# A decoder kernel on 8 cores: cross attention with transposed scores, four banks for scores, and one order of work per engine

**Profiler page.** One profiled execution on the slowest core, in us unless ns is written; L12 is line 12 of the kernel. 1 busy time (PEld: TensorE's weight loads), 2 busy tenths in 40 slices (PEclk: granted clock), 3 DMA queues, 4 the chain that ended last, 5 costly groups with the idle time before them and its releaser, 6 DMA issues.

```text
span 255.6 us, 4323 instructions; the slowest of 8 cores (251.2 to 255.6 us)
## 1 busy us (share of the span) xinstructions
PE 215.6 (84%) x1448; PEld 145.3 (57%) x1448; DVE 174.2 (68%) x450; ACT 120.5 (47%) x289; POOL 68.4 (27%) x91
## 2 busy tenths in 40 slices
PE   8489997898999899888898899989898899683662
PEld 8134454465645458767786789878574355351131
DVE  0296465685668862684488665797898857769983
ACT  2045444347665574676323253334345465644450
POOL 3044017216201000501473033465317300012111
PEclk9999997999999999999999999999999979979555
DMA  5689999200040019300000000000005000000001
GB/s 97 185 188 320 329 277 319 95 0 0 3 164 0 4 67 268 162 0 3 0 1 4 0 0 3 0 3 0 0 0 190 0 0 3 0 0 3 1 0 41
DMA packets 9365, 17.43 MB, mean 68 GB/s; under 512 B 4256, under 2 KB 6560, under 8 KB 8320
## 3 DMA queue, kind: packets, MB, share of 16 engines
q1 hardware_dynamic: 9344, 17.16, 22.4%
HBM read 16.89 MB, written 0.26 MB: 67 GB/s over the span
## 4 chain that ended last, share of the span: by engine, by line
PE 53%; DVE 23%; issue 9%; ACT 6%; POOL 5%; DMA 3%; SPq 0%; POOLq 0%; DVEq 0%; ACTq 0%
PE bank L555 10%; PE bank L564 7%; PE bank L588 6%; DVE row_max L1058 3%; PE bank L728 3%; PE bank L520 3%; PE bank L524 3%; DVE shifted L1066 3%; DMA w_self<-in_self_qkv 3%; PE bank L633 2%; PE bank L693 2%; POOL kdiag L1359 2%; PE bank L463 2%; DVE xs L1130 2%; PE bank L583 2%
## 5 line engine op out<-in xcount | busy, mean ns | idle before, releaser
L1058 DVE TENSOR_REDUCE row_max<-bank 128x4 f32<-128x512 f32 x48 | 32.8, 684 | 12.0 <-PE bank L555 10.6
L841 ACT ACTIVATE probs<-shifted 128x512 f32<-128x512 f32 x48 | 30.3, 632 | 20.1 <-DVE shifted L1066 19.4
L1066 DVE TENSOR_TENSOR shifted<-bank,row_max 128x512 f32<-128x512 f32 x48 | 33.2, 691 | 4.2
L850 ACT COPY probsT<-bank 128x256 f32<-128x256 f32 x96 | 30.7, 370 | 5.4 <-PE bank L564 5.0
L564 PE MATMUL bank<-ident,probs 128*128 128x128 f32 x192 | 32.5, 294 | 0.0
L555 PE MATMUL bank<-kdiag,qkT 64*128 64x512 f32 x80 | 30.8, 640 | 0.8 <-DVE shifted L1066 0.6
L1374 POOL TENSOR_TENSOR rs<-var,minus_half 128x1 f32<-128x1 f32 x12 | 6.6, 548 | 88.5 <-DVE var L1126 88.5
L564 PEld LDWEIGHTS bank<-ident,probs 128*128 128x128 f32 x192 | 22.1, 148 | 9.1 <-issue 7.1
L858 ACT COPY ov_sb<-bank 128x128 f32<-128x128 f32 x40 | 10.6, 265 | 25.3 <-PE bank L588 24.6
L588 PE MATMUL bank<-probsT,v_cross 128*32 128x128 f32 x256 | 17.0, 300 | 5.9 <-ACT probsT L850 5.1
L1359 POOL TENSOR_TENSOR kdiag<-qkT,cross_mask 128x512 f32<-128x512 f32 x16 | 17.2, 1106 | 3.2 <-ACT qkT L809 3.2
(11 more groups left out here) (206 smaller groups left out, 427.0 us busy)
## 6 DMA issues: line engine op xcount, KB each, us to landing
raw<-in_lat_o SPq DMA_DIRECT2D x1, 2048.0 KB, 19.1
w_lora_w<-in_lora_w SPq DMA_DIRECT2D x1, 1280.0 KB, 21.2
raw<-in_lat_kv SPq DMA_DIRECT2D x1, 1024.0 KB, 9.6
w_lora_w<-in_lat_q SPq DMA_DIRECT2D x1, 1024.0 KB, 12.4
w_lora_w<-in_lora_w SPq DMA_DIRECT2D x1, 1024.0 KB, 5.8
raw<-in_bit_gate SPq DMA_DIRECT2D x1, 1024.0 KB, 6.9
raw<-in_bit_val SPq DMA_DIRECT2D x1, 1024.0 KB, 12.3
raw<-in_bit_out SPq DMA_DIRECT2D x1, 1024.0 KB, 14.3
```

Source lines behind the costliest of these rows:

```text
L841: nc.scalar.activation(probs[:, g % 2, :, :], shifted[:, g % 2, :, :], ACT.Exp, scale=float(ph.scale)).then_inc(sem["p_exp"], 1)
L850: nc.scalar.copy(probsT[:, g % 2, 2 * j:2 * j + 2, :].rearrange("p h t -> p (h t)"), pT_bank[j][:, 0:2 * T]).then_inc(sem["pT_sb"], 1)
L1058: V.tensor_reduce(row_max[:, g % 2, :], s_bank[g % 2][:, :].rearrange("p (h t) -> p h t", h=HG), AX_X, ALU.max).then_inc(sem["row_max"], 1)
L1066: V.tensor_tensor(shifted[:, g % 2, :, :], s_bank[g % 2][:, :].rearrange("p (h t) -> p h t", h=HG), bc(row_max[:, g % 2, :], 2, T), ALU.su ...
```

**Old kernel.**

| | before |
|---|---|
| time, median of 3 runs | 258.61 us (257.84 to 264.21) |
| time of the profiled execution | 257.71 us |
| span of its slowest core | 255.6 us |
| TensorE matmul busy | 215.6 us (84%), 1448 instructions |
| VectorE busy | 174.2 us (68%), 450 instructions |
| ScalarE busy | 120.5 us (47%), 289 instructions |
| GpSimd busy | 68.4 us (27%), 91 instructions |
| mean granted TensorE clock, by core | 0.940 to 0.965 |

**Task.**

```python
q = (x @ Wq).reshape(b, n, 32, 8)
k, v = jnp.split(ctx @ Wkv, 2, axis=-1)      # each reshaped to (b, ctx_n, 32, 8)
q = apply_axial_rope(q, pos_map)
k = apply_axial_rope(k, ctx_pos_map)
logits = jnp.einsum('bqhd,bkhd->bhqk', q, k) * scale
w = jax.nn.softmax(logits, axis=-1)
attn = jnp.einsum('bhqk,bkhd->bqhd', w, v).reshape(b, n, 256)
return attn @ Wout + bout
# every stage: x = layernorm(x + stage(x))
# last stage: gate = silu(bit_linear(x, gate_w)); val = bit_linear(x, val_w); bit_linear(gate * val, out_w)
```

**Modification.** In cross attention the plain scores (now of four heads on 32 rows, four such matmuls to four banks, `S_quad`) serve for the row maximum alone. The maximum is written, negated, into gaps between the elements of q, with ones in the gaps of k. q and k with their gaps are transposed (`E`, `kE`), GpSimd spreads q over a block diagonal, and TensorE computes the scores again, transposed and with the maximum subtracted (`C`). ScalarE's exponential of these is what `PV_cross` takes, so that the cross attention has no M, PT, PO or oT. The sums of the probabilities come from 32-column matmuls with ones; VectorE divides once per 16 heads (`N`). Self and latent attention use four score banks, and PT writes its transposes to the bank of its scores, with one copy. The order is now a table per engine. `fill` adds groups of three small matmuls on ones in the last units. Weights of the second cross attention take the place of the first's, and are loaded later.

```diff
-START = ("warm0 xT warm1 qk qkT angles v S0 S1 R0 M0 sines >xT X0 R1 M1 >qk")
...
-    "X1 PT0 <PO7 S2 S3 <oT0 R2 M2 PV0 X2 PT1 R3 M3 PO0 <y <stats PV1 X3 PT2 S4 S5 R4 M4 PO1 PV2 X4 PT3 R5 M5 <var "
-    "PO2 PV3 X5 PT4 S6 S7 R6 M6 PO3 PV4 X6 PT5 R7 M7 <xn PO4 PV5 X7 >quant0 PT6 PO5 PV6 PT7 >quant1 >quant2 >quant3 "
-    "PO6 PV7 >xqT PO7",
...
+ORDER = {
+    "PE": [
+        "xT warm0 warm1 qk qkT v S0 >xT >qk PT0 PT1 PV0 PV1 >qkT PO0 PT2 >v PO1 PT3 PV2 >S0 PV3 PO2 PO3 oT0 y",
+        "PT0 PT1 PV0 PT2 PO0 PV1 PT3 PO1 >kx PV2 PV3 PO2 PO3 oT0 y",
+        "kT kE prep0 v xT q prep1 qT >kx S0 >kT >kE E0 S1 >v C0 C1 >xT E1 PV0 PV1 >q PV2 PV3 C2 C3 PV4 PV5 "
+        ">qT PV6 PV7 >S0 y >E0 prep2",
+        "S1 >xT prep3 >ru0 C0 E1 C1 PV0 PV1 prep4 PV2 PV3 prep5 C2 C3 PV4 PV5 >zT PV6 PV7 >H0 y",
+        "spread H1 D0 >xT D1 >ru0 A Y >zT y",
+        "wsum spread H0 >xT >down H1 >cT D0 >Q0 D1 >Q1 >S0 >Q2 >S1 >Q3 A >S2 Y y",
+        "S3 PT0 PT1 >xT >down PT2 PT3 PV0 PV1 PV2 >cT >Q0 PV3 >Q1 >S0 >Q2 >S1 >Q3 >S2 >>kx oT0 >PT0 >PT1 >S3 "
+        "oT1 >>kT >PT2 y",
+        ">kE PV0 >v PT3 PV1 >xT PV2 >q PV3 oT0 >qT oT1 >>kx >S0 y",
+        ">kT S1 >kE E0 >v C0 >xT E1 C1 PV0 PV1 >q PV2 PV3 C2 C3 PV4 PV5 >qT PV6 >S0 PV7 fill0 fill1 >S1 >E0 "
+        "fill2 y",
+        "C0 fill0 E1 C1 PV0 PV1 C2 PV2 PV3 C3 PV4 PV5 PV6 PV7 >xqT >GV0 >GV1 >GV2 fill1 >GV3 fill2 y",
+        "fill0 fill1 fill2 fill3 fill4 >xqT hT0 >GV0 >GV1 >GV2 hT1 >GV3 y",
+        "fill0 fill1 fill2 fill3 fill4 hT0 hT1 fill5 y",
+    ],
+    "ACT": [
...
+        ">kT E0 >kE >v X0 E1 X1 >xT X2 X3 X4 X5 X6 X7",
+        "qT E0 E1 X0 X1 X2 X3 X4 X5 X6 X7",
+        "xqT gate0 gate1 round0 round1 >xqT hT0 >gate0 >gate1 hT1",
+        "round0 round1 hT0 hT1",
...
+    "DVE": [
...
+        "R5 R6 R7 N0 >q >R0 >R1 >R2 >R3 N1 >R4 >R5 y >R6 >R7 stats var xn",
+        "N0 >quant0 >quant1 >quant2 >quant3 N1 >gate0 >value0 >gate1 >value1 >hidden1 y stats var >hscale0 xn",
+        "hscale1 >quant0 >quant1 >quant2 >quant3 round0 round1 >gate0 >gate1 >value0 >value1 >hidden1 y "
+        ">hscale0 >hscale1 stats >round0 >round1 var xn",
+        "y stats var xn",
...
+                def fill(s, k, ph=ph):
+                    pe.wait_ge(sem["z_ready"], ph.at("z_ready", s, -1))
+                    for _ in range(3):
                         pe.matmul(back[:, 0:128], ones[:, :], ones[:, :], start=True, stop=True)
...
+                def kE_step(s, ph=ph):
+                    pe.wait_ge(sem["kT_sb"], ph.at("kT_sb", s))
+                    pe.wait_ge(sem["gaps"], ph.at("gaps", s))
+                    for c in range(4):
+                        mm = pe.transpose(front[:, c * T:(c + 1) * T],
+                                          kx[s][:, 64 * c:64 * c + 64, :].rearrange("p x e -> p (x e)"), ident[:, :])
+                    mm.then_inc(sem["kE_ps"], 1)
+                def S_quad(s, i, ph=ph):
+                    before = (ph, s - 1) if s else (phases[ph.index - 1], NB - 1)
+                    if i:
+                        pe.wait_ge(sem["row_max"], ph.at("row_max", s, QG - 1))
+                    elif before[0].kind == "cross":
+                        pe.wait_ge(sem["p_exp"], before[0].at("p_exp", before[1]))
+                    else:
+                        pe.wait_ge(sem["pT_sb"], before[0].at("pT_sb", before[1]))
+                    pe.wait_ge(sem["qkT_sb"], ph.at("qkT_sb", s))
+                    pe.wait_ge(sem["k_diag"], ph.at("k_diag", s, i))
+                    for r in range(QG):
+                        rows = slice(32 * r, 32 * r + 32)
+                        keys = kdc[s][rows, HG * i:HG * i + HG, :]
+                        mm = pe.matmul(bank[r][:, :], qkT[rows, s, i, :], keys.rearrange("p h t -> p (h t)"),
+                                       start=True, stop=True)
+                    mm.then_inc(sem["quad_ps"], 1)
+                def E_step(s, i, ph=ph):
+                    pe.wait_ge(sem["qk_sb"], ph.at("qk_sb", s))
+                    pe.wait_ge(sem["gaps"], ph.at("gaps", s))
+                    pe.wait_ge(sem["row_max"], ph.at("row_max", s, QG * i + QG - 1))
+                    before = (ph, s - 1) if s else (phases[ph.index - 1], NB - 1)
+                    name = "o_T" if before[0].kind == "cross" else "o_norm"
+                    pe.wait_ge(sem[name], before[0].at(name, before[1]))
+                    for c in range(2):
+                        mm = pe.transpose(pv_bank[i][:, (2 + c) * T:(3 + c) * T],
+                                          qx[s][:, 128 * i + 64 * c:128 * i + 64 * c + 64, :].rearrange("p x e -> p (x e)"),
+                                          ident[:, :])
+                    mm.then_inc(sem["mT_ps"], 1)
+                def C_step(s, p, ph=ph):
+                    pe.wait_ge(sem["q_diag"], ph.at("q_diag", s, p))
+                    if p == 0:
+                        pe.wait_ge(sem["kE_sb"], ph.at("kE_sb", s))
+                    if p < 2:
+                        pe.wait_ge(sem["row_max"], ph.at("row_max", s, QG + 2 * p + 1))
+                    else:
+                        pe.wait_ge(sem["p_exp"], ph.at("p_exp", s, 2 * p - 3))
+                    for h in range(2):
+                        rows = slice(64 * h, 64 * h + 64)
+                        mm = pe.matmul(bank[2 * (p % 2) + h][:, :], kTx[s][rows, p, :],
+                                       qdiag[s][rows, p, :, :].rearrange("p j t -> p (j t)"), start=True, stop=True)
+                    mm.then_inc(sem["st_ps"], 1)
+                def PV_cross(s, g, ph=ph):
+                    i, r = g // QG, g % QG
+                    if g == 0:
+                        pe.wait_ge(sem["v_sb"], ph.at("v_sb", s))
+                    pe.wait_ge(sem["p_exp"], ph.at("p_exp", s, g))
+                    o_bank = pv_bank[i]
+                    for j in range(HG):
+                        c0 = PAD + 32 * (16 * i + 4 * j + r) - 8 * r
+                        pe.matmul(o_bank[32 * j:32 * j + 32, 0:T], v_pad[:, s, c0:c0 + 32], probsT[:, g % 2, j, :],
+                                  start=(r == 0), stop=(r == QG - 1), skip_group_check=True)
+                    for j in range(HG):
+                        mm = pe.matmul(o_bank[32 * j:32 * j + 32, T:2 * T], ones_pad[:, PAD - 8 * r:PAD - 8 * r + 32],
+                                       probsT[:, g % 2, j, :], start=False, stop=(r == QG - 1),
+                                       skip_group_check=True)
+                    mm.then_inc(sem["pv_ps"], 1)
...
                 def S(s, g, ph=ph):
...
+                    for r in range(HG):
+                        pe.matmul(s_bank[r][:, :], identb[:, :], causal[:, :, :].rearrange("p h t -> p (h t)"),
+                                  start=True, stop=False)
+                    for c in range(2):
+                        pe.wait_ge(sem["k_diag"], ph.at("k_diag", s, c))
+                        for r in range(HG):
+                            rows = slice(32 * r, 32 * r + 32)
+                            mm = pe.matmul(s_bank[r][:, 2 * T * c:2 * T * (c + 1)], qkT[rows, s, c, :],
+                                           kdiag[rows, s, 2 * c:2 * c + 2, :].rearrange("p h t -> p (h t)"),
+                                           start=False, stop=(c == 1))
+                            if c:
+                                mm.then_inc(sem["s_ps"], 1)
...
+                def X_cross(s, g, ph=ph):
+                    act.wait_ge(sem["st_ps"], ph.at("st_ps", s, g // 2))
+                    act.wait_ge(sem["pv_ps"], ph.at("pv_ps", s, g - 2))
+                    nc.scalar.activation(probsT[:, g % 2, :, :].rearrange("p j t -> p (j t)"), bank[g % 4][:, :],
+                                         ACT.Exp, scale=float(ph.scale)).then_inc(sem["p_exp"], 1)
...
+                def row_max_cross(s, g, ph=ph):
+                    if g == 0:
+                        dve.wait_ge(sem["gaps"], ph.at("gaps", s))
+                    dve.wait_ge(sem["quad_ps"], ph.at("quad_ps", s, g // QG))
+                    V.tensor_reduce(qx[s][:, 32 * g:32 * g + HG, 1], bank[g % QG][:, :].rearrange("p (h t) -> p h t", h=HG),
+                                    AX_X, ALU.max, negate=True).then_inc(sem["row_max"], 1)
+                def N_step(s, i, ph=ph):
+                    dve.wait_ge(sem["pv_ps"], ph.at("pv_ps", s, QG * i + QG - 1))
+                    V.reciprocal(den_rec[:, :], pv_bank[i][:, T:2 * T]).then_inc(sem["den_rec"], 1)
+                    dve.wait_ge(sem["den_rec"], ph.at("den_rec", s, i))
+                    V.tensor_tensor(oT[:, s, i, :], pv_bank[i][:, 0:T], den_rec[:, :], ALU.mult).then_inc(sem["o_T"], 1)
...
+                    pool.wait_ge(sem["kx_ps"], ph.at("kx_ps", s))
+                    P.memset(kx[s][:, :, 1], 1.0).then_inc(sem["gaps"], 1)
+                    P.memset(qx[s][:, :, 1], 0.0).then_inc(sem["gaps"], 1)
                     pool.wait_ge(sem["kx_read"], ph.at("kx_read", s))
```

(90 more changed lines are left out.)

176 lines of the change are left out of this document (102 added, 74 removed), and 40 rows, old and new, of tables (ORDER, SCHEDULE).

**Estimate beforehand.** The prediction took the chain of waits to bound the cross attentions before the change and TensorE after it; 16 us there, 3 us at the end and 1 us in self attention gave 20 us, so 238 us, range 227 to 249 us.

**Outcome.** The kernel now needs 3.5% less time.

The changed kernel takes 252.54 us (median of four, 247.78 to 259.87) beside 258.23 us for the kernel before. In executions of both where no core was held back the ratio is 0.965, with a 95% interval of 0.953 to 0.976: about 249.1 us, 9 us less, where 20 us had been forecast. In the profiled execution, 255.12 us long, core 0 ran at half clock for some 30 us, from 41 to 71 us, so I read core 5 of the changed kernel beside core 5 of the kernel before (span 252.3 us).

A forecast was written before the change was run, and what follows sets the result against it.

The forecast's parts named there:

- Eight groups take about 19.3 us, TensorE needs 14, so each of four sequences gains about 4 us: 16 us: Cross attentions: score matmuls of two groups start 4.82 us apart; with the chain shortened, TensorE sets the pace, gaining 16 us.
- in the cross stages no engine is full: Cross attentions: group pairs wait in turn for scores, maximum, subtraction, exponential, transposes and values, 4.82 us per two groups.
- The 14 us for the heads: Cross attentions: TensorE's estimated work per sequence after the change, 2.3 + 4.5 + 5.8 + 1.5 = 14 us.
- The other side: Cross sequence starts: E, GpSimd's diagonal, C and exponential open, some 4 us each, about 258 us; 0.06 within 2%, 0.03 slower.
- GpSimd stays under the pace: Cross attentions: GpSimd's block diagonals grow from four to six at 1.1 us, 6.6 us, still under TensorE's pace.
- The end gains 3 us by the order and the clock: Kernel's last 16 us, at half clock: first sequence's gate and value work moves ahead, fills may hold the clock; 3 us.
- Self attention gains 1 us: Self attention: fewer score passes give about 1 us.

The follow-up runs named there:

- the kernel with the early front: Changed kernel with the first cross sequence's input normalisation, kx, kT, kE, v and xT ahead of self attention's last steps, q and qT before weight products: 251.59 us, ratio 0.969.

**Why the forecast had the direction right and half the size wrong.**

The main cause of the measured outcome: TensorE sets the pace of the cross attentions, and it had only 8.9 us of waits in the two stages together before the change. The change took 8 us of TensorE's work off them (79.9 to 71.9 us busy, fills left out), but its waits grew to 13.2 us, because each cross sequence now goes through a string of hand-overs before its loop starts: scores, four maxima, scores, four maxima, transposes, a copy, GpSimd's diagonals, the second scores. So the two stages became 3 us shorter in place of 16.

A loop of two groups takes 2.1 us instead of 4.8, and inside the loops of the first cross attention TensorE waits 0.1 us; all but that of its 6.6 us of waits there are in the two openings. With the maxima alone left out, TensorE's instructions unchanged, the ratio to the kernel before went from 0.965 to 0.946, 4.9 us. With 32 matmul calls of the plain scores left out as well the ratio was 0.959, at a lower clock in the first cross attention on every core; where the clock held, in and just ahead of the second, 3.0 us of the 4.3 us of calls left out came off the time.

- *"Eight groups take about 19.3 us, TensorE needs 14, so each of four sequences gains about 4 us: 16 us", after "in the cross stages no engine is full".* This is the step that failed. It sets the pace of one quiet stretch, in which TensorE waits 1.3 of 4.8 us, against TensorE's work for the heads alone. In the whole stages TensorE also does projections, output products and weight products, and was busy 46.1 of 49.7 us and 33.8 of 39.1 us. Taking 16 us from their 88.7 us leaves 72.7 us, about its work after the change with no wait at all; but it waits 13.2 us. Nor were the 19.3 us a sequence's time: the kernel before ran the first groups of a sequence under the last of the one before it, and its last cross sequence took 16.6 us from z to z (the residual sum that ends a sequence's stage, to the next one) on the core read here (17.5 us on others, at a lower clock), where the new one takes 15.0 us. The 14 us for the heads were a little high: the values and ones of two groups take 1.0 us and not 1.4, which makes about 12 us a sequence. The first cross attention went from 49.7 to 50.1 us, the second from 39.1 to 35.7 us.
- *The other side, "a string stands open at every sequence's start, some 4 us each".* The mechanism was right and kept out of the sum. Ahead of the first sequence of the first cross attention TensorE waits 4.7 us and between its two sequences 1.8 us; without fills, 3.0 us between those of the second. Measured by their removal, the maxima are 2.7, 0.1, 0.8 and 0.1 us of the time by sequence. With them gone, TensorE works without a gap for 7.8 us between the sequences of the second cross attention, and 3.1 us of that are fills. A kernel with no maxima, with q's transposes in another bank and made early, and with four fills less took 46.2 us instead of 48.6 us for the last step of the latent attention and the second cross attention; TensorE worked 2.9 us less in it and waited no less (3.7 us, 3.2 us before), so no run shows that the rest of the string costs time between two sequences once the maxima are gone. In the first cross attention that run was spoilt by its own order; there the kernel without maxima still leaves TensorE 4.2 us of waits, instead of 6.6 us. The Trainium skill, "PSUM — Partial Sum Buffer", section "PSUM bank collisions raise a hardware error", says that two engines may not use one bank in the same 32 partitions at the same time; by that rule the transposes have to wait for a division that reads other columns of their bank. No run here shows a collision.
- *GpSimd stays under the pace.* Right for its sum, 16.3 us of q's diagonals in all, 1.04 us each; what it left out is that the first diagonals of an opening can lie on the path: one of 1.05 us ahead of the last cross sequence, two of them, 2.05 us, ahead of the first.
- *The end gains 3 us by the order and the clock.* It gained 2.5 us, and by the order, as far as these runs show. The kernel before with fills had a clock of 0.92 there instead of 0.77, and took the same 15.70 us from the last cross z to the next, VectorE being busy for 14.42 of them; the changed one needs 10.42 us. Without the fills the changed kernel took 249.5 us, ratio 0.969, within the interval of the one with them.
- *Self attention gains 1 us.* It ended 4.5 us earlier, but 0.4 us of that were lost again by the end of the first cross attention, as work that the kernel before did inside it was moved behind it. A kernel that opened the first cross sequence earlier had spans about 2 us shorter on the two cores whose clock held, and gained nothing in the measured time (0.969).
- *Not in the forecast: the clock in the first cross attention.* In the profiled execution core 0 shows half clock from 41 to 71 us, from the last steps of self attention on, and a first cross z at 82.6 us against 74.5 us on core 1; from there on the two run alike, and their spans differ by 8.3 us. No core of the kernel before shows a low clock between 50 and 70 us. As the slowest core is the metric, this may be why the single times scatter more (247.8 to 259.9 us) than those before (257.5 to 264.2 us); only one of those executions has a trace.

What stays open: which of the other hand-overs hold the 4.2 us of waits that stay in the first cross attention without the maxima; how much the clock took in executions without a trace; and how much of the 3.8 us that the routed MLP lost is only work shifted from the latent attention (which gained 2.6).

**What to carry to other kernels.**

A pass that must be finished before the next can start, here the maxima of 16 heads before the second scores, stands ahead of every sequence with its whole string, however fast the loop behind it is, and what no other work covers is lost; price it from z to z (from the residual sum of one sequence to that of the next), not by the loop's pace, and take the old kernel's figure from z to z too. Before forecasting a gain for a stage, add up how long its busiest engine is idle in the whole stage: here TensorE was idle 8.9 us in the two cross attentions, and 16 us of gain at equal work could not come out of them. And watch the clock when TensorE's work is taken away: a kernel with 32 matmul calls less had a lower granted clock in the first cross attention on all eight cores, and was no faster. For the tail, ask which engine is busy for the whole stretch before feeding another one's clock.

**What the runs showed of the hardware.**

- Row of the granted clock of the profiled execution, core 0 of the changed kernel:

```profile
PEclk9999997555589999999999997999999999999979
```

In the same execution this core is at 1.2 GHz for some 30 us (41 to 71 us) and core 1 has a clock of 1.00 from 50 to 70 us, which is 2.4 GHz; all eight cores of the kernel before have 1.00 there. What the low core did before it fell: in the kernel with the early front, whose core 0 runs at half clock from 54 to 64 us, TensorE's waits between 38 and 53 us were none longer than 1.5 us (for GpSimd's rotated q), the others between 0.5 and 1.0 us. Seven groups of three small matmuls in such gaps brought 1.00 to all eight cores there. The Trainium skill, "TensorE: Matmul & The Clock Gate", section "HAM oscillation — how this bites in real kernels", tells of kernels whose clock falls when TensorE waits for data. The trace agrees in kind, with waits for other engines in place of DMA.
- Four score matmuls of 32 rows x 512 columns, in four row groups and to four banks, take as long as two of 64 rows: the next work starts 1.07 us after them in the chain of waits, and 1.06 us after a pair of 64 rows.
- VectorE's reciprocal of 128x128 took 0.96 us, its product of the same size 0.29 us, so one reciprocal of 128 columns per 16 heads is no gain over one of 4 columns per group (0.18 us): eight take 7.6 us, the 32 that they replace took 5.6 us.
